# Cross-attention on eight cores: twenty warm-up matmuls in place of eleven

**Trace summary.** How to read it: one execution, slowest core, us unless ns; L and a number is a source line. 1 busy time by engine, 2 the same in 40 slices (tenths; PEclk the granted TensorE clock), 3 DMA queues, 4 the chain that set the end, 5 groups by cost and what they waited for, 6 DMA issues and landing times.

```text
span 131.6 us, 1619 instructions; the slowest of 8 cores (129.7 to 131.6 us)
## 1 busy us (share of the span) xinstructions
PE 118.4 (90%) x550; PEld 98.6 (75%) x550; DVE 92.8 (70%) x160; ACT 73.8 (56%) x140; POOL 58.9 (45%) x56
## 2 busy tenths in 40 slices
PE   6819999999999999999999999999999999999200
PEld 6717888888888788888889888888888888888100
DVE  0239868999999999992856722899952792238881
ACT  4054625998798799905259951690083704508710
POOL 2000000030868231699940335969449103942980
PEclk9999999999999999999999999999999999999975
DMA  3899999206999360001500000000002200030034
GB/s 110 128 377 361 280 319 334 87 0 211 357 177 291 57 271 5 0 0 19 220 0 0 5 0 0 0 0 2 0 5 80 80 0 0 20 139 0 34 126 159
DMA packets 5911, 14.00 MB, mean 106 GB/s; under 512 B 784, under 2 KB 1552, under 8 KB 5520
## 3 DMA queue, kind: packets, MB, share of 16 engines
q1 hardware_dynamic: 5904, 13.91, 34.0%
HBM read 11.81 MB, written 2.10 MB: 106 GB/s over the span
## 4 chain that ended last, share of the span: by engine, by line
PE 82%; DMA 5%; POOL 4%; ACT 3%; DVE 1%; POOLq 1%; issue 0%; DVEq 0%; SPq 0%
PE bank L236 57%; PE bank L258 16%; DMA xT_in<-in_x_cols 5%; PE bank L326 3%; PE bank L291 2%; POOL y_rstd L922 2%; POOL xT_in L928 2%; PE bank L299 1%; ACT k_squares L496 1%; PE bank L278 1%; POOLq L45 1%; PE bank L274 1%; PE bank L275 1%; DVE xT_in L713 1%; ACT xT_hi L430 0%; ACT wt_hi L437 0%
## 5 line engine op out<-in xcount | busy, mean ns | idle before, releaser
L886 POOL TENSOR_TENSOR q_squares<-q_squares 128x512 f32<-128x512 f32 x3 | 4.7, 1577 | 29.7 <-ACT q_squares L447 29.7
L466 ACT ACTIVATE probs<-bank,s_bias 128x512 f32<-128x512 f32 x8 | 5.5, 687 | 17.4 <-DVE s_bias L663 17.4
L236 PE MATMUL bank<-pT_hi,c_hi 128*128 128x512 f32 x36 | 14.4, 401 | 0.0
L236 PE MATMUL bank<-pT_hi,c_lo 128*128 128x512 f32 x36 | 14.1, 391 | 0.0
L236 PE MATMUL bank<-pT_lo,c_hi 128*128 128x512 f32 x36 | 14.0, 390 | 0.0
L236 PE MATMUL bank<-kT_hi,qT_hi 128*128 128x512 f32 x32 | 12.6, 395 | 0.0
L236 PE MATMUL bank<-kT_hi,qT_lo 128*128 128x512 f32 x32 | 12.5, 390 | 0.0
L236 PE MATMUL bank<-kT_lo,qT_hi 128*128 128x512 f32 x32 | 12.5, 390 | 0.0
L896 POOL TENSOR_TENSOR c_lo<-c_in,c_hi 128x384 fp32r<-128x384 f32 x8 | 10.1, 1286 | 1.3 <-ACT c_hi L430 1.3
L886 POOL TENSOR_TENSOR k_squares<-k_squares 128x512 f32<-128x512 f32 x3 | 3.9, 1299 | 13.1 <-ACT k_squares L447 13.1
L661 DVE TENSOR_REDUCE s_max<-bank 128x1 f32<-128x512 f32 x8 | 5.5, 686 | 5.9 <-PE bank L236 5.9
(11 more groups left out here) (136 smaller groups left out, 335.9 us busy)
## 6 DMA issues: line engine op xcount, KB each, us to landing
c_in<-in_ctx_rows SPq DMA_DIRECT2D x2, 768.0 KB, 6.6
q_raw<-in_w_text SPq DMA_DIRECT2D x4, 256.0 KB, 6.9
xT_in<-in_x_cols SPq DMA_DIRECT2D x4, 256.0 KB, 7.1
probs<-in_w_out SPq DMA_DIRECT2D x4, 256.0 KB, 9.2
xT_in<-in_x_cols SPq DMA_DIRECT2D x1, 1024.0 KB, 9.1
y<-in_x_rows SPq DMA_DIRECT2D x1, 1024.0 KB, 9.3
xT_in<-in_x_rows SPq DMA_DIRECT2D x1, 1024.0 KB, 5.0
out_rows<-y SPq DMA_DIRECT2D x4, 256.0 KB, 2.5
```

Of the source, the lines that this page charges most:

```text
L236: last = nc.tensor.matmul(psum, l, r, start=(k == 0 and n == 0), stop=(k == chunks - 1 and n == 2))
L466: nc.scalar.activation(probs[:, t, :], S[t][:, :], ACT.Exp, scale=SCALE, bias=s_bias[:, t:t + 1], accum_out=p_sum[:, t:t + 1]).then_inc(s_ ...
L886: nc.gpsimd.tensor_tensor(side.squares[:, 0, :], side.squares[:, 0, :], side.squares[:, c, :], ALU.add).then_inc(side.added, 1)
```

**Starting point.**

| what | value |
|---|---|
| time, three runs | 135.56 us median (135.16 to 135.8) |
| span of the profiled execution, slowest core | 131.6 us (core 1) |
| spans of the other cores 0, 2 to 7 | 130.0, 131.1, 131.5, 130.0, 130.8, 129.7, 131.1 us |
| mean granted clock of the cores | 0.967 to 0.981 |
| TensorE busy, core 1 | 118.4 us, 90% |
| VectorE, ScalarE, GpSimd busy, core 1 | 92.8, 73.8, 58.9 us |
| TensorE's share of the chain of waits, core 1 | 82% |
| TensorE busy from 4 to 6 us, core 6 | 1.51 us |
| first data matmul on cores 0, 5 | 6.68, 6.73 us |
| wait of TensorE for wa_lo of the last audio chunk, core 0 | 1.28 us, until 26.54 us |
| wa_lo of the last audio chunk, core 1 | starts 28.09 us, takes 0.74 us |

**Computes.**

```python
# H_l: (16, 512, 512), H_a: (16, 512, 384)
text_p  = einsum('bld,dh->blh', H_l, W_text) + b_text
audio_p = einsum('bsd,dh->bsh', H_a, W_audio) + b_audio
Q = layer_norm(text_p, g1, beta1);  K = layer_norm(audio_p, g2, beta2);  V = audio_p
alpha = softmax(einsum('blh,bsh->bls', Q, K) / sqrt(512))
out = layer_norm(einsum('bls,bsh->blh', alpha, V) @ W_out + b_out + H_l, g_out, beta_out)
```

**Patch.** The constant that sets the number of warm-up calls goes from 11 to 20. Nothing else is touched.

```diff
-    WARM_UP = 11
+    WARM_UP = 20
```

**Estimate beforehand.** On the slowest core TensorE waits for data, then runs at half clock. Core 1: 131.6 less 1.1 is 130.5; core 3 129.9, core 0 130.0 + 0.5; slowest about 130.7, 0.9 less: 134.7 us, range 133.7 to 136.0.

**Outcome.** Change in run time: -1.0%.

Twenty warm-up calls took 133.86 us (median of 20 runs, 132.62 to 136.34); eleven took 135.44 us beside them (20 runs, 133.65 to 137.45). The ratio is 0.9899, with a 95% interval of 0.9874 to 0.9924: about 1.4 us less.

The account below looks back on a forecast made before the run.

Parts of the forecast that it names:

- The nine added calls: TensorE warm-up: eighteen more records last 4.1 us at half clock, half that once it is up; end at 7.5 to 8.5 us.
- The late core: Core 1, first data on TensorE: idles about 1 us instead of 3.37, should keep its clock; span 131.6 - 1.1 = 130.5 us.
- the 1.1 us that VectorE gains: Core 1, before wa_lo of the last audio chunk: VectorE, full there, gains the 1.1 us it waited for the bias matmul.
- The early cores: Cores whose data comes early start 1.3 to 1.9 us later; core 0 may end at 130.0 + 0.5 us.
- core 3 wins 1.6 us: Core 3: the delay fills its 1.87 us wait for wa_lo; about 1.6 us of slow passes go, ending at 129.9 us.
- The slowest core gains 0.9 us: Whole kernel: the slowest core comes to about 130.7 us, 0.9 us less, giving a predicted time of 134.7 us.
- Way to slower: Clock stays half through added calls; early cores start 3.5 us late, recover 1.5 to 1.9: about 136.1 us; slower 0.17.

Follow-up runs that it names:

- a second comparison: Twenty calls again against eleven calls, on the one chip that ran four of the kernels: 132.89 us against 133.80, ratio 0.9926.
- a third one: Eleven calls unchanged and twenty calls on another chip: eleven 133.75 us (ratio to its equal 1.0037), twenty 132.36 us (four runs, ratio 0.9898).

**Why the prediction was right, and which size was off.**

The main cause of the 1.4 us is the clock of TensorE when the first data comes. With eleven calls the warm-up ends at 5 to 6 us and the data reaches the cores between 6.5 and 10.4 us; most late cores are at half clock by then, because the clock rose and fell again in the wait (calls of 4.1 us, then 3.7 us of idleness) or because it hadn't risen by the end of the calls (5.06 us). The twelve matmuls of their first chunk take 4.1 to 5.3 us instead of 2.8. The metric is the slowest core, and in both traces of eleven calls that was one of them. With twenty calls none of 24 core traces had a half-clock pass there. A kernel with eleven calls and then a wait without work, which starts its data as late as twenty calls do, kept no gain clear of the noise (133.59 us, ratio 0.9986, six of eight cores with half-clock passes, where twenty calls took 132.89). The same eleven calls begun 1.8 us later, so that they end just before the data, left one such core of eight; their ratio of 0.9904 leaves out four slower runs, and over all ten the median is 0.7 us below that of eleven calls at their old place. So the later start by itself isn't the cause, and more calls aren't needed for most of the gain; what counts is that TensorE works until its data is near.

- *The nine added calls, eighteen records, would end the warm-up at 7.5 to 8.5 us, since the clock rises within it.* Right within 0.4 us: 7.1 to 8.7 us on the eight cores.
- *The late core idles about 1 us, keeps its clock and comes out with the 1.1 us that VectorE gains, 130.5 us.* Right in kind. The cores that did wait, 1.18 us on core 7 and 0.99 us on core 4, kept full pace. Core 1 itself was no late core in the new profile: it didn't wait at all. It ran its first chunk in 2.83 us instead of 4.90, VectorE's wait for the bias matmul was gone, and it ended at 129.9 us, so its own 130.5 was not put to the test.
- *The early cores lose up to 0.5 us and core 3 wins 1.6 us, since its wait for wa_lo is filled and the slow passes behind it go.* Only partly shown. Core 3 ended at 130.9 us, not at 129.9. Core 0 went from 130.0 to 130.5 us as forecast, which is luck, since the lower clock took about 2 us there that nobody had reckoned with; in the two later traces it ended at 129.4 and 129.0. The wait for wa_lo vanished in the new profile, but there a lower clock helped to fill it; in two later traces of twenty calls at full clock it was 0.6 to 2.0 us on every core, and one core with a wait of 2.02 us had the slow passes again and ended last, at 131.6 us. Twenty calls don't remove that second stop; thirty removed it on seven of eight cores, and took as long as twenty (132.81 against 132.89 us).
- *The slowest core gains 0.9 us: 134.7 us.* The direction and the range (133.7 to 136.0) held; the measured gain was larger, 1.4 us by the ratio, to 133.86 us. The sum itself stood up well where the clock was full. In a second comparison the same change took 133.80 us to 132.89, the forecast 0.9. There and in a third one the slowest core's span, by the median of all runs, was 131.9 and 132.0 us with eleven calls and 131.0 and 130.5 with twenty; the forecast had 131.6 and 130.7. So its starting point, a single execution, was 0.3 to 0.4 us low and its end about right. What the sum did not have is the first comparison itself: both kernels were slower in it, eleven calls by 1.6 us (135.44) and twenty by 1.0 to 1.5 (133.86), and the new one ran at a lower clock for some 15 us. Where the rest of the 1.4 us comes from isn't shown. The 0.9 us also lies close enough to the measured interval (1.0 to 1.7 us) that chance can be part of it.
- *Way to slower: the clock stays at half through the added calls, so that the warm-up ends at 10.2 us.* It didn't: forty records took 6.1 to 7.7 us, against 9.2 at half clock. Even so late an end would cost little, as the thirty calls show: they ended at 9.3 to 10.8 us.

The Trainium skill, in the page "TensorE: Matmul & The Clock Gate", section "The HAM clock gate (the 'warmup' mystery)", says that "the default state is throttled, and activity releases the throttle". The traces agree: 22 records took between 4.1 and 5.1 us, depending on when the clock rose, and the eleven calls were just about enough to raise it, on some cores not quite.

What stays open is the granted clock of 0.81 from 14 to about 30 us, on all eight cores of the profiled execution after. It cost about 2 us of passes on each core, part of which would otherwise have been the wait for wa_lo. It was in no other trace of this study, of eleven, twenty or thirty calls, so twenty calls don't bring it about by themselves. But it was very probably in all twenty runs of twenty calls of the first comparison: their mean granted clock was 0.950 to 0.960, against 0.955 in the traced one and 0.977 to 0.982 in the fourteen runs of the same kernel in the two later comparisons. Sixteen us at 0.81 in a span of 130 would lower the mean by 0.023, which is an estimate from these rows and just that distance. So it seems to go with the chip or its condition; on which chip the first comparison ran isn't on record. For the eleven calls of that comparison no clocks are on record. Their median, 1.6 us above the 133.80 and 133.85 elsewhere, would fit the same level. The profile before doesn't show it, and its slowest span of 131.6 us is like those of the later comparisons (medians 131.9 and 132.0); where it was taken isn't on record either. The Trainium skill, in the page "TensorE: Matmul & The Clock Gate", section "Seeing it yourself", passage on the peak-current limiter, tells of such a level: 13/16 of the clock, for a whole die, once three of its cores run dense matmuls, held while the load lasts. The level agrees (13/16 is 0.8125, measured 0.81 on core 1). That it lasts doesn't: the clock was back at 1.00 from 35 to 90 us with TensorE busy throughout. In the other traces all eight cores worked without it.

**What to carry to other kernels.**

Warm-up matmuls have to reach near the arrival of the data, on the core where it comes last: behind twenty calls, waits of up to 1.5 us left the clock up on all 24 core traces. Their place in time counts before their number, but there must be enough of them that the clock rises at all; eleven calls, 5.0 us, sometimes weren't. Once the clock has risen they cost half (about 0.12 us a record against 0.23), and a later wait can give back what an early core loses, so in this kernel too many (thirty, 132.81 us) cost less than too few (eleven, 133.80). Where the metric is the slowest of eight cores, one trace is one draw: look at the first data of every core in more than one execution, and set the profiled execution beside the median, before you say what the late ones may win. Where the two disagree, as 133.5 and 135.4 us did here, compare the granted clocks of the timed runs too: the profile may come from other conditions.

**What the runs showed of the hardware.**

- The arrival of the first data isn't a property of a core: core 3 began its data at 6.53 us in one trace of eleven calls and at 10.35 in another.
- An idle stretch near 2 us may or may not cost the clock. Waits of 1.87, 2.02 and 2.04 us were followed by half-clock passes; waits of 1.97 and 1.88 us were not.
- A wait doesn't need to be long if the clock was never up: after 22 records at half pace (5.06 us) and only 1.31 us of waiting, one core's first pass took 2.05 us.
- The granted clock can miss what the passes show. Before the change core 1 had passes of 2.05, 1.91 and 1.52 us from 9.42 to 14.32 us, where later ones took 1.07, and these are its windows of TensorE from 10 to 14 us (granted clock in the third place from the end):

```profile
10.00:12.00 2.00, 2.00 (x6) 1.00 1.06 386
12.00:14.00 2.00, 2.00 (x6) 1.00 1.01 301
```

  The lengths of equal matmuls are the safer sign.
- A third level of the granted clock, 0.81, held for about 15 us on all cores of one traced execution and then ended while TensorE went on working. The mean clocks (0.950 to 0.960, elsewhere 0.977 to 0.982) speak for its being there in all twenty runs of that comparison.
